# Emptying a value accumulator out of PSUM on ScalarE, and multiplying by the reciprocals on GpSimd one head at a time

## The edit

VectorE no longer empties `pv0`. ScalarE, which already copied `pz`, now first copies all of `pv0` (128x512) to one of four tiles `Ww`, each of one pair, and `z_copied` stands for both copies. On GpSimd each duo has four multiplications of 64 rows where it had two of 128: rows 0 to 63 of `Ww` by the first softmax's reciprocals, rows 64 to 127 by the second's, into `ua` and `ub` at the rows of the pair. `rAB` is therefore filled one softmax to a half of the partitions. The subtraction, the square and VectorE's last multiplication then work on `ua`, of which there is one, so GpSimd waits for the previous duo's `attn_set` and `sqn_set`. For the memory, `run` shares `meanS`, and small tiles of the beginning move.

```diff
@@ -247,8 +247,6 @@
     lamcol = at(base, "lamcol", [128, 1], F32)
     lam11 = at(base, "lam11", [1, 1], F32)
     l11b = at(base, "l11b", [1, 1], F32)
-    lrow = at(base, "lrow", [1, HD], F32)
-    lqs = [at(base, f"lqs{i}", [1, HD], F32) for i in range(4)]
     subgs = at(base, "subgs", [128, 1], F32)
     cvecs = at(base, "cvecs", [128, 8], F32)
     siluc = at(base, "siluc", [128, 8], BF16)
@@ -287,6 +285,8 @@
     msq1 = at(sp_, "msq1", [128, QT], F32)
     xb = [at(sp_, f"xb{i}", [128, QT], BF16) for i in range(4)]
     xs = [at(sp_, f"xs{i}", [128, QT], BF16) for i in range(4)]
+    lrow = at(sp_, "lrow", [1, HD], F32)
+    lqs = [at(sp_, f"lqs{i}", [1, HD], F32) for i in range(4)]
     sp_.close()
 
 
@@ -296,8 +296,9 @@
     qq = [at(sa, f"qq{i}", [128, QT], BF16) for i in range(2)]
     eA = [at(sa, f"eA{i}", [128, 1024], BF16) for i in range(2)]
     eB = [at(sa, f"eB{i}", [128, 1024], BF16) for i in range(2)]
-    Aw = [at(sa, f"Aw{i}", [128, QT], F32) for i in range(2)]
-    Bw = [at(sa, f"Bw{i}", [128, QT], F32) for i in range(2)]
+    Ww = [at(sa, f"Ww{i}", [128, QT], F32) for i in range(4)]
+    ua = at(sa, "ua", [128, QT], F32)
+    ub = at(sa, "ub", [128, QT], F32)
     zs = [at(sa, f"zs{i}", [128, QT], F32) for i in range(2)]
     rAB = at(sa, "rAB", [128, 2 * QT], F32)
     rb = at(sa, "rb", [128, QT], F32)
@@ -321,7 +322,6 @@
     rstd = at(sa, "rstd", [128, QT], F32)
     ab = at(sa, "ab", [128, QT], F32)
     db = at(sa, "db", [128, QT], F32)
-    run = at(sa, "run", [128, QT], F32)
     gs = [at(sa, f"gs{i}", [128, QT], F32) for i in range(2)]
     th = [at(sa, f"th{i}", [128, QT], F32) for i in range(2)]
     qtmp = [at(sa, f"qtmp{i}", [128, QT], F32) for i in range(4)]
@@ -352,6 +352,8 @@
     wgs = [wob[:, 2048 * i:2048 * (i + 1)].bitcast(FP8) for i in range(2)]
     wus = [wob[:, 4096 + 2048 * i:4096 + 2048 * (i + 1)].bitcast(FP8) for i in range(2)]
     diag, hmx, s1b, scb = gs, th, meanS, rstd
+
+    run = meanS
 
     def pq(ic):
 
@@ -491,10 +493,10 @@
                 elif s == e + 6:
                     y.wait_ge(sm("rec_stored"), 16 * (dd + 1))
                     if dd:
-                        y.wait_ge(sm("ratio_used"), dd)
-                    for pl in range(2):
-                        y.dma_start(rAB[64 * pl:64 * (pl + 1), :].rearrange("p (r c) -> p r c", r=2),
-                                    bass.AP(dr["rscr"], 4096 * i + 512 * pl, [[0, 64], [1024, 2], [1, 512]])).then_inc(sm("ratio_in"), 16)
+                        y.wait_ge(sm("ratio_used"), 2 * dd)
+                    for r in range(2):
+                        y.dma_start(rAB[64 * r:64 * (r + 1), :],
+                                    bass.AP(dr["rscr"], 4096 * i + 1024 * r, [[0, 64], [1, 1024]])).then_inc(sm("ratio_in"), 16)
                 elif s == ms + 1:
                     y.wait_ge(sm("ms_set"), dd + 1)
                     y.dma_start(bass.AP(dr["mscr"], 4096 * i, [[512, 2], [1, 512]]),
@@ -627,19 +629,23 @@
                 load_sum((m + 5) // 2)
 
         def normalize(dd):
-            i, n = dd % 2, 4 * dd
             step = sm("norm_pool")
             g.wait_ge(sm("ratio_in"), 32 * (dd + 1))
-            g.wait_ge(sm("pv_copied"), 2 * dd + 2)
-            g.tensor_tensor(Aw[i][:], Aw[i][:], rAB[:, 0:QT], ALU.mult).then_inc(step, 1)
-            g.tensor_tensor(Bw[i][:], Bw[i][:], rAB[:, QT:2 * QT], ALU.mult).then_inc(sm("ratio_used"), 1)
-            g.wait_ge(step, 2 * dd + 1)
-            g.wait_ge(sm("ratio_used"), dd + 1)
-            g.tensor_tensor(Aw[i][:], Aw[i][:], Bw[i][:], ALU.subtract).then_inc(step, 1)
-            g.wait_ge(step, 2 * dd + 2)
+            g.wait_ge(sm("z_copied"), 2 * dd + 2)
+            if dd:
+
+                g.wait_ge(sm("attn_set"), dd)
+                g.wait_ge(sm("sqn_set"), dd)
+            for pl in range(2):
+                w, rows, cols = Ww[(2 * dd + pl) % 4], slice(64 * pl, 64 * (pl + 1)), slice(QT * pl, QT * (pl + 1))
+                g.tensor_tensor(ua[rows, :], w[0:64, :], rAB[0:64, cols], ALU.mult)
+                g.tensor_tensor(ub[rows, :], w[64:128, :], rAB[64:128, cols], ALU.mult).then_inc(sm("ratio_used"), 1)
+            g.wait_ge(sm("ratio_used"), 2 * dd + 2)
+            g.tensor_tensor(ua[:], ua[:], ub[:], ALU.subtract).then_inc(step, 1)
+            g.wait_ge(step, dd + 1)
             if dd:
                 g.wait_ge(sm("ms_mm"), dd)
-            g.tensor_tensor(sqn[:], Aw[i][:], Aw[i][:], ALU.mult).then_inc(sm("sqn_set"), 1)
+            g.tensor_tensor(sqn[:], ua[:], ua[:], ALU.mult).then_inc(sm("sqn_set"), 1)
 
         def load_w(n):
             if n >= 2:
@@ -823,7 +829,6 @@
             n, j = s // 8, s % 8
             t.wait_ge(sm("exp_b"), s + 1)
             if j == 0 and n:
-                t.wait_ge(sm("pv_copied"), n)
                 t.wait_ge(sm("z_copied"), n)
             a, b, v = eA[s % 2], eB[s % 2], vv[n % 2]
             for h in range(2):
@@ -1028,6 +1033,9 @@
 
                 n = s // 8 - 1
                 s_.wait_ge(sm("pvz_mm"), s)
+                if n >= 4:
+                    s_.wait_ge(sm("ratio_used"), n - 3)
+                s_.copy(Ww[n % 4][:], pv0[:, :])
                 if n >= 2:
                     s_.wait_ge(sm(f"z_stored{n % 2}"), 16 * (n // 2))
                 s_.copy(zs[n % 2][:], pz[:, :]).then_inc(sm("z_copied"), 1)
@@ -1208,15 +1216,6 @@
         v.wait_ge(sm("gp_set"), 1)
 
 
-        def evacuate(n):
-            dd, i, pl = n // 2, (n // 2) % 2, n % 2
-            v.wait_ge(sm("pvz_mm"), 8 * (n + 1))
-            if dd >= 2:
-                v.wait_ge(sm("attn_set"), dd - 1)
-            rows = slice(64 * pl, 64 * (pl + 1))
-            v.tensor_copy(Aw[i][rows, :], pv0[0:64, :])
-            v.tensor_copy(Bw[i][rows, :], pv0[64:128, :]).then_inc(sm("pv_copied"), 1)
-
         rc = Chain(sm("rec_step"))
 
         def reciprocals(dd):
@@ -1270,7 +1269,7 @@
             v.wait_ge(sm("sqn_set"), dd + 1)
             if dd >= 16:
                 v.wait_ge(sm("o_mm"), 8 * (dd // 8 - 1))
-            v.scalar_tensor_tensor(attnq[dd % 16][:], Aw[dd % 2][:], gpcol[:, 0:1], rb[:], ALU.mult, ALU.mult).then_inc(sm("attn_set"), 1)
+            v.scalar_tensor_tensor(attnq[dd % 16][:], ua[:], gpcol[:, 0:1], rb[:], ALU.mult, ALU.mult).then_inc(sm("attn_set"), 1)
 
 
         def residual1(f, oc):
@@ -1490,8 +1489,6 @@
                 spread_x(f)
 
         for s in range(end_step + 1):
-            if s >= 8 and s % 8 == 0 and s // 8 <= 64:
-                evacuate(s // 8 - 1)
             for key in fill.get(s, []):
                 kind, f = key[0], key[1]
                 if kind == "G" and key[3] == 1:
```

## The program it belongs to

```python
mod = (silu(c) @ wmod).reshape(8, 6, 1, -1)
sa, ca, ga, sb, cb, gb = (mod[:, 0], ..., mod[:, 5])     # ga, gb kept at least 0.25 from 0
h = layernorm(x) * (1 + ca) + sa
q = rope(h @ Wq); k = rope(h @ Wk); v = h @ Wv            # 32 heads of 32 for q and k, 16 of 64 for v
probs = softmax(q k^T / sqrt(32)).reshape(b, 16, 2, s, s)
w = probs[:, :, 0] - lam * probs[:, :, 1]
attn = w @ v
attn = attn * rsqrt(mean(attn * attn) + 1e-5) * subln_g * (1 - LAMBDA_INIT)
x = x + ga * (attn @ Wo)
h = layernorm(x) * (1 + cb) + sb
# bitlinear: activations rounded to 8 bit by their token's maximum, weights to -1, 0, 1
x = x + gb * bitlinear(silu(bitlinear(h, w_gate)) * bitlinear(h, w_up), w_down)
```

## Baseline

| | |
|---|---|
| median of 3 runs | 2467.06 us (2462.09 to 2469.03) |
| the profiled execution's own time | 2462.77 us |
| its span on the slowest core | 2461.7 us |
| TensorE (PE) matmuls busy | 1923.3 us, 78% |
| VectorE (DVE) busy | 1501.0 us, 61% |
| ScalarE (ACT) busy | 1344.9 us, 55% |
| GpSimd (POOL) busy | 490.7 us, 20% |
| chain that ended last | PE 42%, DVE 18%, DMA 17%, issue 12%, ACT 4%, POOL 3% |

### Profiler output for the unedited kernel

The page is one execution under the profiler, slowest core; times in us unless marked ns, Lnnn a source line. Parts: engine busy times, 40 slices in busy tenths (PEclk is TensorE's granted clock), DMA queues, the critical chain, the costliest instruction groups (busy, mean ns, idle before and its releaser), DMA issues.

```text
span 2461.7 us, 37075 instructions; the slowest of 8 cores (2430.8 to 2461.7 us)
## 1 busy us (share of the span) xinstructions
PE 1923.3 (78%) x10952; PEld 642.6 (26%) x10952; DVE 1501.0 (61%) x2661; ACT 1344.9 (55%) x1455; POOL 490.7 (20%) x482
## 2 busy tenths in 40 slices
PE   2457896766667575999899789987988998587968
PEld 1123331111111121333223223332322333133423
DVE  3343784566546566666654756667376656667882
ACT  3233566766767566677666577776757777000100
POOL 3122562322222222112011112111111210300000
PEclk8778996555665687999989899998989999698969
DMA  9859884666687752332335333232542222151103
GB/s 195 167 75 223 265 273 145 221 203 204 216 233 220 205 178 54 89 103 81 70 87 154 92 84 94 86 70 70 158 113 78 90 87 59 57 167 47 69 1 111
DMA packets 178848, 319.96 MB, mean 130 GB/s; under 512 B 52380, under 2 KB 89500, under 8 KB 170208
## 3 DMA queue, kind: packets, MB, share of 16 engines
q0 software_dynamic: 55344, 190.86, 27.9%
q1 hardware_dynamic: 123312, 126.73, 18.7%
HBM read 301.77 MB, written 43.01 MB: 140 GB/s over the span
## 4 chain that ended last, share of the span: by engine, by line
PE 42%; DVE 18%; DMA 17%; issue 12%; ACT 4%; POOL 3%; SPq 3%; DVEq 1%; ACTq 0%; POOLq 0%
PE pm L855 8%; PE pv L855 7%; PE pv L832 6%; PE pb L818 4%; PE pz L835 3%; PE pm L869 3%; PE pv L869 3%; DMA zt<-zscr 2%; DMA qd<-qo 2%; ACT eB L1022 2%; DMA wfp<-wd 2%; DMA wmb<-wmod 2%; PE pv L743 2%; DMA zscr<-zs 1%; PE pv L893 1%
## 5 line engine op out<-in xcount | busy, mean ns | idle before, releaser
L1020 ACT ACTIVATE eA<-pb,mneg 128x1024 bf16<-128x1024 f32 x512 | 570.7, 1115 | 486.1 <-PE pb L818 484.9
L1022 ACT ACTIVATE eB<-pb,mneg 128x1024 bf16<-128x1024 f32 x512 | 568.0, 1109 | 0.0
L832 PE MATMUL pv<-eA,vv 128*64 128x512 bf16 x1024 | 384.1, 463 | 116.7 <-DVE Bw L1218 116.7
L833 PE MATMUL pv<-eB,vv 128*64 128x512 bf16 x1024 | 384.7, 464 | 0.0
L818 PE MATMUL pb<-qq,kk 32*128 32x512 bf16 x2048 | 304.1, 440 | 88.9 <-ACT eB L1022 69.5
L855 PE MATMUL pv<-xqt,wob 128*128 128x512 bf16 x1024 | 259.8, 390 | 30.9 <-DVE xqt L1371 18.0
L855 PE MATMUL pm<-xqt,wob 128*128 128x512 bf16 x1024 | 251.4, 381 | 9.1 <-DVE prod L1395 8.3
L835 PE MATMUL pz<-eA,c_o 128*32 128x512 bf16 x1024 | 233.8, 450 | 0.0
L835 PE MATMUL pz<-eB,c_o 128*32 128x512 bf16 x1024 | 233.5, 449 | 0.0
L1038 ACT ACTIVATE th<-gs 128x512 f32<-128x512 f32 x128 | 80.7, 630 | 261.5 <-DVE gs L1384 261.3
L869 PE MATMUL pv<-prod,wds 128*128 128x512 bf16 x576 | 150.5, 411 | 27.7 <-DVE prod L1444 23.6
(11 more groups left out here) (214 smaller groups left out, 2751.6 us busy)
## 6 DMA issues: line engine op xcount, KB each, us to landing
wfp<-wd POOLq DMA_DIRECT2D x32, 1024.0 KB, 7.9
xt<-wg POOLq DMA_DIRECT2D x16, 1024.0 KB, 10.9
xt<-wu POOLq DMA_DIRECT2D x16, 1024.0 KB, 7.2
kk<-kd SPq DMA_DIRECT2D x128, 128.0 KB, 3.1
wfp<-wg POOLq DMA_DIRECT2D x16, 1024.0 KB, 7.9
vv<-vd SPq DMA_DIRECT2D x64, 256.0 KB, 3.8
rAB<-rscr SPq DMA_DIRECT2D x64, 256.0 KB, 4.3
wfp<-wu POOLq DMA_DIRECT2D x16, 1024.0 KB, 8.5
```

Of the source, the lines that this page charges most:

```text
L832: t.matmul(pv0[0:64, :], va, a[:, hs], start=first, stop=last, tile_position=(0, 0))
L833: t.matmul(pv0[64:128, :], va, b[:, hs], start=first, stop=last, tile_position=(0, 64), skip_group_check=True)
L1020: s_.activation(eA[s % 2][:], pb0[:], AF.Exp, scale=float(SCAL), bias=mneg[:, 2 * p:2 * p + 1]).then_inc(sm("exp_a"), 1)
L1022: s_.activation(eB[s % 2][:], pb1[:], AF.Exp, scale=float(SCAL), bias=mneg[:, 2 * p + 1:2 * p + 2]).then_inc(sm("exp_b"), 1)
```

## Expected

The prediction took TensorE to set the pace in the 512 steps, idling at pair ends until VectorE empties the accumulator. Sum: 2467 - 50 + 25 - 5, about 2437 us, range 2395 to 2480 us.

## On the chip

New time over old: 0.9927, so faster.

The changed kernel took 2452.95 us (median of 12 runs), the kernel before 2464.84 us (12 runs on the same chip). The ratio is 0.9927, with a 95% interval of 0.9901 to 0.9953: about 18 us faster. The two medians include executions in which one half of the chip ran slower; the ratio leaves them out, which is why it is further from 1 than they are. The profiled execution took 2453.54 us.

A forecast was written before the change was run, and what follows sets the result against it.

The forecast's parts named there:

- taking this wait away is the gain: End of each pair: most of TensorE's 116.7 us waiting for VectorE's second copy should go, about 95 us.
- Half given back: Half of about 95 us returns as TensorE's wait for the mean square behind VectorE's reciprocals; gain about 50 us.
- the stages that wait for VectorE: Gate and up stages: a few microseconds gained where they wait for VectorE, 5 us in the sum.
- ScalarE's copy: Ends of pairs: the new copy delays the next exponentials by 0.59 us; some 0.4 us at 64 ends, 25 us loss.
- the four multiplications: On GpSimd: they lengthen TensorE's wait for the mean square, one reason for letting half come back; no separate size.

## Review

### Why the prediction was right, and which of its terms were not

**The main cause of the gain is VectorE's time.** The change takes 88 us of copies (64 of 683 ns and 64 of 694) from VectorE, and gives ScalarE 37.6 us in their place. With the copies put back on VectorE and all else as changed, the kernel took 1.0115 of the time before, against 0.9927 with them on ScalarE: 46 us (at 2467 us), give or take 13. That VectorE's load alone, without TensorE's place behind the copy, costs this much is shown by the kernel in which ScalarE makes the copy and VectorE does two operations of its own at the old place, for which nobody waits: it was 82 us slower than the changed one. With the copies on VectorE but one in place of two, 44 us less for VectorE, the kernel took 1.0030: 21 us for half of the work. By that rate, an estimate, the whole work is worth 42 of the 46 us, but up to 17 of the 21 us can come from TensorE's waits for the copy ending 0.69 us sooner, so the share of each isn't settled.

**It is not that TensorE no longer stands in front of the copy.** The prediction said that TensorE stops at the end of each pair until a late VectorE has copied, and that taking this wait away is the gain. The wait did vanish (116.7 us on the slowest core, 124.5 in the mean of eight). But with VectorE's old burden put back where nothing waits for it, the kernel was 82 us slower than the changed one on the same chip (1.0270 against 0.9939), although TensorE had no wait for a copy of VectorE's. The load put back was heavier than the copies (109 us of work against 88, and 90 us of waiting for the end of the pair), and 20 of the 82 us were matmuls that took longer at a lower granted clock; but it is far more than the gain that the missing wait should have kept. A late VectorE reaches TensorE by other ways: through its results for the feed-forward part, where over 40 us of waits were added in that run, and through its reciprocals and its ternary weights, then GpSimd, then the matmul of the square. With the change alone, TensorE's waits for the square rose from 29.4 to 103.3 us a core. An example from the changed kernel, lines of its timeline of VectorE, GpSimd and TensorE (start, us, operation, idle before):

```profile
562.33 0.23 DVE L1230 TENSOR_SCALAR rec<-rec,lamcol 128x8 f32<-128x8 f32 x1
...
566.81 1.13 POOL L660 DMA_DIRECT2D wuq<-wqn  x1 [13.33 <-DVE wqn L1130]
...
570.66 0.76 POOL L660 DMA_DIRECT2D wuq<-wqn  x1 [2.20 <-DVE wqn L1130]
571.41 0.53 POOL L654 DMA_DIRECT2D wfp<-wu  x1
571.97 1.27 POOL L641 TENSOR_TENSOR ua<-Ww,rAB 64x512 f32<-64x512 f32 x1
573.30 1.26 POOL L642 TENSOR_TENSOR ub<-Ww,rAB 64x512 f32<-64x512 f32 x1
574.63 1.26 POOL L641 TENSOR_TENSOR ua<-Ww,rAB 64x512 f32<-64x512 f32 x1
575.95 1.26 POOL L642 TENSOR_TENSOR ub<-Ww,rAB 64x512 f32<-64x512 f32 x1
...
577.35 2.06 POOL L644 TENSOR_TENSOR ua<-ua,ub 128x512 f32<-128x512 f32 x1
578.39 3.16 DVE L1130 SCALAR_TENSOR_TENSOR wqn<-wfp,nhcol,wgt 128x2048 fp8e4<-128x2048 f32 x1
579.61 2.84 POOL L648 TENSOR_TENSOR sqn<-ua 128x512 bf16<-128x512 f32 x1 [0.20 <-POOL ua L644]
...
583.11 0.64 PE L837 MATMUL pv<-eA,vv 128*64 128x512 bf16 x1 [20.64 <-POOL sqn L648]
```

TensorE waits 20.64 us here, from 562.47 us on. VectorE finished this duo's reciprocals only then (562.33), and they go through DRAM; GpSimd's last issues before the multiplications waited until 570.66 us for VectorE's ternary weights; then four multiplications of 1.27 us, a subtraction and a square follow.

**Half given back: right in kind, and it was more.** The prediction let half of some 95 us come back as the wait for the square. Of 125 us, 74 came back there and 28 at ScalarE's copies, the exponentials and `attnq`. In the first tile of queries, where VectorE also makes the weights ternary and over half of the waits for the copy had been (64.4 us), the tile is only 3 us shorter: all of TensorE's waits fell by 18 us there, and its matmuls took 15 us more (259 to 274 us busy) at a granted clock of 0.602 in place of 0.630, for which the prediction had no term. The move by itself was worth the 46 us above, after ScalarE's copies are paid. Before them, with the 4 to 18 us that they cost, that is 50 to 64 us, where the prediction had 50, and 5 for the stages that wait for VectorE. That this size came out near is in part luck, since it was worked out from a wait that mostly moved elsewhere.

**ScalarE's copy: sized too high.** The prediction took 25 us for it, because TensorE already waited for the exponentials at the end of a pair. With the copy cut from 0.59 to 0.17 us at 60 of 64 ends the kernel took 0.9914 in place of 0.9927, 3 us less (10 when the mean of the eight cores is compared and not the slowest); the traces show 0.30 us for each pair in tiles 3 and 4 and 0 to 0.1 us in tiles 1 and 2, 12 us at most. For the whole copy that is 4 to 18 us, an estimate by the length of what was cut.

**GpSimd: the term that was missing.** The prediction named the four multiplications only as something that lengthens the wait, without a price of its own. They cost 22 us: with two of 128 rows in place of four of 64, the kernel took 0.9840. With the copies left on VectorE, all the rest of the change together cost 28 us against the kernel before (1.0115). Read so, the change is a gain of 46 us and a loss of 28, and the 18 us that were measured are what is left (both are taken from the same run, so that they add up is no test). The length of the chain to the square is the smaller part: with two multiplications put back behind the square, where TensorE's next wait isn't on them, the time was again 0.9927, and the waits for the square rose by 5.5 us only. What comes in is that VectorE's own operations get longer while GpSimd works: it was busy 1415.9 us with two multiplications, 1437.8 with the two behind the square, 1449.0 in the changed kernel. The traces show the collisions one by one. Over the eight cores of the changed kernel 117 of the 1024 `gs<-th,gs`, whose inputs are both in SBUF, took over 750 ns, and each of the 117 ran while GpSimd computed; before it was 33, with two multiplications 78, with two more behind the square 105, and none of these ran without GpSimd. The Trainium skill, SBUF — State Buffer, section "Who interferes with whom", states that a VectorE instruction with two SBUF inputs contends with a GpSimd instruction that reads SBUF, over a port pair that is an exclusive lock, and that one with at most one SBUF input outside its two-port modes doesn't contend. This trace agrees: `gs<-th,gs`, both inputs in SBUF, went from 703 to 782 ns, and `prod<-pm,gs`, one in PSUM, stayed at 692, also in the 59 times that it ran beside GpSimd. That these longer operations make up the whole of the 22 us is not shown. Not settled is how much of the 22 us in tile 1 is instead the weight loads and stores, which GpSimd issues behind its multiplications.

**The total.** The sum was 2467 - 50 + 25 - 5 = 2437 us, a gain of 30. Measured was a gain of 18 (0.9927; 15 us when the same two kernels were compared again on another chip). ScalarE's term, too high by some 7 to 21 us, stood where GpSimd's 22 to 28 us were missing, and these two errors partly cancel, which is luck. The direction and the range held.

### What to carry to other kernels

When one in-order engine is late everywhere, price a change by the microseconds that it takes from that engine, not by the waits that name it: a wait removed at one place comes back behind the engine's next result. It is not one for one: here 88 us less for VectorE were worth 46. Count instructions as well as bytes, for an operation on half the partitions can cost as much as on all; splitting one by rows doubles it. Work added on GpSimd was not free for VectorE here, even where TensorE's next wait wasn't on it. And compare TensorE's busy time beside its waits: where the granted clock falls, part of a removed wait is lost in longer matmuls.

### What the runs showed of the hardware

- Time doesn't follow the number of partitions. GpSimd's float32 multiplication of 512 columns has a median of 1264 ns on 64 rows and 1264 ns on 128; VectorE's copy out of PSUM took 683 and 694 ns on 64 rows and 688 on 128. The lines are of the changed kernel and of the one before (min/median/max in ns):

```profile
L641 POOL TENSOR_TENSOR ua<-Ww,rAB x64: 1251/1264/14105, 461.6 to 2125.7; 64x512 f32<-64x512 f32 x64
```

```profile
L634 POOL TENSOR_TENSOR Aw<-Aw,rAB x32: 1256/1264/13760, 474.1 to 2115.1; 128x512 f32<-128x512 f32 x32
```

- ScalarE empties a 128x512 float32 bank in 587 ns, against 688 on VectorE, and a copy of 16 columns still takes 173.
- `gs<-th,gs` on VectorE got longer by 79 ns in the mean when GpSimd worked 93 us more, but its median moved only from 685 to 686 ns: a few of the 128 are long, up to 1758 ns, and the rest are as before (on all cores the long ones are 117 of 1024, mean 1488 ns, and the others took 688 ns). A mean alone would look like a slower engine; it is a matter of collisions.
- In the first tile of queries the granted clock was 0.617 to 0.630 in the three kernels with the copy on VectorE, and 0.583 to 0.603 in those with it on ScalarE, with 259 to 264 us and 272 to 280 us of busy TensorE for the same matmuls.
